# The experts' broadcast table of a gated cross-attention and mixture-of-experts kernel: built on GpSimd, or stored and reloaded by DMA

## The chip, the cores and the metric

The kernel runs on one core of a Trainium2 chip. The metric is the device time of one execution in microseconds; the median of three runs is given. Engines are called TensorE (PE), VectorE (DVE), ScalarE (ACT), GpSimd (POOL) and SyncE (SP, here it only issues DMAs).

## What is computed

Two blocks of a gated transformer decoder run in one launch, on `x` of 2 x 512 x 128 and a context `ctx` of 2 x 77 x 128, all float32:

```python
x = x + tanh(g_xattn[0]) * perceiver_attention(ctx, layernorm(x))   # 16 heads of 64, LN of both inputs
x = x + tanh(g_ffn[0])   * moe(layernorm(x))      # 64 experts, top 8, 64 slots each, and a shared expert
x = x + tanh(g_xattn[1]) * bidaf_attention(layernorm(x), ctx)
x = x + tanh(g_ffn[1])   * task_mlp(layernorm(x)) # weights mixed from 8 sets by a gate
```

The first line normalises `x` (twice over, folded into one root) and `ctx`, projects them to queries, keys and values, and runs softmax attention over 512 + 77 keys for each of the 16 heads. The second line routes each token to 8 of 64 experts. An expert takes its first 64 tokens only.

## The kernel before, in words

The 1024 tokens are 8 tiles of 128 rows: `xs` holds `x`, `cs` the context. Every engine has its own instruction list; semaphores order them, and an engine does its list strictly in order.

The start goes so. SyncE issues the loads: `xs` of the first batch, `cs`, the small parameters, `xs` of the second batch, `wx` and `wo` (the attention weights of the first pair of heads), then eleven later weights. VectorE measures the first batch and the context (`measure`) and normalises them (`normalise_first`, L756: four `ya`, two `cn`), each instruction raising `lat_normed`; then the same for the second batch. TensorE keeps its clock up with 12 idle products of `ones_f` (L1191), turns the four `ya` and the two `cn` (L1198, L1201), and projects keys and queries (`proj_k`, `proj_q`, L1216, L1235). ScalarE saves the turned tiles as `kvT`, then makes the first rounded copies of keys and queries, `kk` (L531) and `qq` (L538). Before those it waits for `pads` 6 (L519), as VectorE does before its own part (L804): the pads are the halves of `qlm`, `kk` and `ko` that must be 0 or 1.

GpSimd fills constants meanwhile, in this order: `ones_f`, `ident` and the mask; the six pads, three for each batch (L385, L386); `spread` by a memset of 128x8192 bf16 (L388); `before`, `ones_b`, `tokid`, `comb` by small memsets; a select over all of `spread` that writes a 1 where a column's block of 64 has the number of the row (L394); a select over `before`; eight small selects on `comb`; and counts by `iota` up to L417. After that it has nothing to do until the attention.

`spread` is a constant of 128 rows and 128 x 64 columns: row p is 1 in columns 64p to 64p+63, 0 elsewhere. The MoE stage multiplies slices of it with `valT` (L1502), so that one row of a table of slots is copied to 64 rows.

The attention is 16 units: 8 pairs of heads by 2 batches. Unit (i, b) computes its own scores, exponentials and values, and beside them the projections and row maxima of the unit after it. The first unit's projections stand ahead of the loop. For each next pair SyncE loads `wx` once unit (i, 1)'s V projection has read the old one (L318, a wait for `x_full`). GpSimd adds the exponentials (`psm`, L438, L446), and in the first unit of a pair it splits the new `wx` into `wqk_hi` and `wqk_lo` between two of these additions (L426, L429). TensorE reads them in the first projection of the next pair (L1217).

SyncE's list after the first loads is: the `wx` and `wo` loads of the loop, the stores of `ya` and `wgt` rows, the expert weights, the output. An `Order` object (`po`) counts an engine's own instructions, and `settle` waits for all that were marked.

Of the kernel before, what the change touches and what calls it, by code (L numbers as in the profile page):

```python
# [5 lines left out]
ALU = mybir.AluOpType  # L6
# [4 lines left out]
BF16 = mybir.dt.bfloat16  # L11

P = 128
# [40 lines left out]
def flamingo_block(nc, x_in, ctx_in, small_in, wqkv_in, wout_in, rw_in, wgu_in, wdn_in, wsgu_in, wsdn_in,  # L54
                   wqv_in, gw1_in, gw2_in, w1_in, tw1_in, w2_in, tw2_in, tb2_in, out):
    B, N, D = x_in.shape
    M = ctx_in.shape[1]
    TILES = N // P
# [26 lines left out]
    with ExitStack() as stack:  # L85
        def sb(name, shape, dt=F32):
            return stack.enter_context(nc.sbuf_tensor(name, shape, dt))
# [3 lines left out]
        def sem(name):  # L91
            if name not in sems:
                sems[name] = stack.enter_context(nc.semaphore(name))
            return sems[name]
# [2 lines left out]
        token_rows = nc.dram_tensor("rows", [T * P, D + E], F32).ap()  # L97
        rows_t = token_rows.rearrange("(t p) c -> p t c", p=P)

        psum = stack.enter_context(nc.psum_tensor("psum", [P, 8 * 512], F32))  # L100

        def bank(k, n=1):
# [26 lines left out]
        ones_b = sb("ones_b", [P, P], BF16)  # L129
        before = sb("before", [P, P], BF16)  # L130
        spread = sb("spread", [P, P * 64], BF16)
        slot_of = sb("slot_of", [P, 1])
        minus_slot = sb("minus_slot", [P, 1])
        slotsx = sb("slotsx", [P, CAP, EG], BF16)
# [153 lines left out]
        def over_pairs(eng, body):  # L288
            body(0, True, False)
            with eng.Fori(1, HP - 1) as i:  # L290
                body(i, False, False)
            body(HP - 1, False, True)
# [8 lines left out]
        def _(sp):  # L301
# [25 lines left out]
            for dst, src in later:  # L327
                name = {"wgu": "wgu_loaded", "wdn": "wdn_loaded"}.get(dst.name, "weights_loaded")
                sp.dma_start(dst[(slice(None),) * len(dst.shape)], src).then_inc(sem(name), 16)

            over_pairs(sp, pair)

            def load_blend(q, k):
# [24 lines left out]
            for k in range(T // 2):  # L358
                b, t = 2 * k // TILES, 2 * k % TILES
# [10 lines left out]
        def _(pool):  # L370
            po = Order(pool, sem("pool_self"))
# [8 lines left out]
                               base=0, pattern=[[-1, P]], channel_multiplier=1).then_inc(sem("consts"), 1)  # L380
            pool.affine_select(out=mask4[:, :, :], in_=mask4[:, :, :], compare_op=ALU.not_equal, fill=1.0,
                               base=0, pattern=[[-1, TILES], [0, P]], channel_multiplier=1).then_inc(sem("consts"), 1)
            for b in range(B):
                for t in (qlm[b], kk[b]):
                    pool.memset(t[:, :, :].bitcast(F32), 0.0).then_inc(sem("pads"), 1)  # L385
                pool.memset(ko[b][:, :, :].bitcast(F32), 1.0).then_inc(sem("pads"), 1)  # L386

            po.mark(pool.memset(spread[:, :], 0.0))  # L388
            po.mark(pool.memset(before[:, :], 1.0))
            po.mark(pool.memset(ones_b[:, :], 1.0))  # L390
            po.mark(pool.memset(tokid[:, :, :], 0.0))
            po.mark(pool.memset(comb[:, :], 0.0))
            po.settle()
            pool.affine_select(out=spread[:, :], in_=spread[:, :], compare_op=ALU.not_equal, fill=1.0,  # L394
                               base=0, pattern=[[-1, P], [0, 64]], channel_multiplier=1).then_inc(sem("consts2"), 1)
            pool.affine_select(out=before[:, :], in_=before[:, :], compare_op=ALU.is_gt, fill=0.0,
                               base=0, pattern=[[1, P]], channel_multiplier=-1).then_inc(sem("consts2"), 1)
            for q in range(NQ):
                po.mark(pool.affine_select(out=comb[:, :], in_=comb[:, :], compare_op=ALU.not_equal, fill=float(P),
                                           base=-QR * q, pattern=[[0, 1]], channel_multiplier=1))  # L400
                po.settle()
                po.mark(pool.affine_select(out=comb[:, :], in_=comb[:, :], compare_op=ALU.not_equal, fill=1.0,
                                           base=-QR * q - 1, pattern=[[0, 1]], channel_multiplier=1))
# [6 lines left out]
            po.settle()  # L410
            pool.iota(slotsx[:, :, :], pattern=[[1, CAP], [0, EG]], base=1, channel_multiplier=0,
                      allow_small_or_imprecise_dtypes=True).then_inc(sem("consts2"), 1)
            n = 3
            for sign, dst in ((1, slot_of), (-1, minus_slot)):
                for h in range(2):
                    pool.wait_ge(sem("consts2"), n)
# [1 line left out]
                              allow_small_or_imprecise_dtypes=True).then_inc(sem("consts2"), 1)  # L418
                    n += 1

            pool.wait_ge(sem("consts2"), 7)


            def split_weights(i):
# [313 lines left out]
        def _(dve):  # L738
# [202 lines left out]
            for k in range(2):  # L941
# [4 lines left out]
                for t in range(TILES * k, TILES * (k + 1)):  # L946
# [18 lines left out]
            dve.wait_ge(sem("queue_full"), 1)  # L965
            dve.scalar_tensor_tensor(out=val[:, :, :], in0=bank(7).rearrange("p (t e) -> p t e", e=E), scalar=1.0,
                                     in1=chosen[:, :, :], op0=ALU.add, op1=ALU.mult).then_inc(sem("val_ready"), 1)
            dve.wait_ge(sem("consts2"), 7)
            dve.wait_ge(sem("val_ready"), 1)
            vo.mark(dve.tensor_scalar(valb[:, :, :], val[:, :, :], CAP + 1.0, None, ALU.min))  # L970
            vo.settle()
# [214 lines left out]
        def _(pe):  # L1186
# [262 lines left out]
            keep_clock(5, 4)  # L1449
            pe.wait_ge(sem("chosen_ready"), 1)  # L1450
            pe.wait_ge(sem("lg_ready"), 2)
            pe.wait_ge(sem("consts2"), 7)
            ch = chosen[:, :, :].rearrange("p t e -> p (t e)")
            pe.matmul(bank(7), before[:, :], ch, start=True, stop=False)
            for s in range(1, T):
# [133 lines left out]
            for t in range(T):  # L1589
                b = t // TILES  # L1590
# [30 lines left out]
            for n, (left, right) in enumerate(((hqh, 1), (f3, 2), (hcT, 0))):  # L1621
# [7 lines left out]
                for t in range(T):  # L1629
                    b = t // TILES  # L1630
# [52 lines left out]
            for n in range(B * FC):  # L1683
                b, c = n // FC, n % FC
# [88 lines left out]
```

## Time and profile before

| | us |
|---|---|
| median of three runs | 516.46 (516.35 to 518.25) |
| the profiled execution | 517.7 |
| its span, first to last instruction | 515.7 |
| TensorE busy | 470.3 (91% of the span) |
| VectorE busy | 371.7 (72%) |
| ScalarE busy | 279.1 (54%) |
| GpSimd busy | 217.1 (42%) |
| mean granted clock of TensorE | 0.96 |

The profile shows one execution. A timeline row gives the start from the span's beginning, the duration, engine, line, operation, the tiles written and read, the shape, and in brackets how long the engine stood idle before it and what released it. The duration includes time in which the instruction has begun but can't go on. A merged row (x4) runs from the first start to the last end. The granted clock is a share of TensorE's full speed. "Landing" of a DMA is the time from its issue to the semaphore.

### The profile page before, as it was taken

To read this page: it belongs to the slowest core of one execution; us is meant where nothing else is said; L and a number is where in the kernel's file an instruction comes from. 1 tells how busy PE (TensorE), PEld (TensorE's weight loads), DVE (VectorE), ACT (ScalarE), POOL (GpSimd) and SP (SyncE) were. 2 spreads that over 40 slices of the span, in tenths; PEclk is the share of its full clock that TensorE was granted. 3 is DMA by queue.
4 is the path that set the end of the run, shared out by engine and by line. 5 is a ranking of instruction groups with operands and counts; after the bars stand their busy time and mean duration, and the time that the engine had idled before them with its cause. 6 is when DMAs were issued, how large, how long until landed. Compare 5 with 4: busy or idle time off the path is not lost.

```text
span 515.7 us, 7619 instructions
## 1 busy us (share of the span) xinstructions
PE 470.3 (91%) x2571; PEld 287.5 (56%) x2571; DVE 371.7 (72%) x582; ACT 279.1 (54%) x488; POOL 217.1 (42%) x150
## 2 busy tenths in 40 slices
PE   3198999999999999999999999994789999989897
PEld 3174555556555555555655554472356666577646
DVE  7977658788787878878878786688466875568641
ACT  1167657656755765775585573322247676637312
POOL 9922575466448438537735743002424422000000
PEclk8589999999999999999999999998679999999999
DMA  8000000000000000000000000013367788300001
GB/s 227 25 0 17 1 1 15 1 5 15 0 5 15 0 20 0 0 20 0 0 20 0 5 1 1 6 42 71 81 185 180 185 214 218 103 1 2 1 1 42
DMA packets 13899, 22.29 MB, mean 43 GB/s; under 512 B 2867, under 2 KB 9141, under 8 KB 13877
## 3 DMA queue, kind: packets, MB, share of 16 engines
q1 hardware_dynamic: 12341, 18.85, 13.4%
q0 software_dynamic: 1536, 3.15, 2.6%
q8 instruction: 14, 0.23, 0.2%
q14 instruction: 8, 0.07, 0.0%
HBM read 20.68 MB, written 1.31 MB: 43 GB/s over the span
## 4 chain that ended last, share of the span: by engine, by line
PE 75%; DVE 11%; ACT 5%; issue 4%; DMA 3%; POOL 1%; POOLq 0%; DVEq 0%
PE psum L1295 15%; PE psum L1283 10%; PE psum L1284 7%; PE psum L1261 6%; PE psum L1247 3%; PE psum L1511 3%; PE psum L1307 3%; PE psum L1315 3%; DMA xr<-rows,tok 2%; PE psum L1502 2%; PE psum L1217 2%; DVE cn L756 2%; PE psum L1534 2%; PE psum L1668 1%; PE psum L1702 1%
## 5 line engine op out<-in xcount | busy, mean ns | idle before, releaser
L524 ACT ACTIVATE pt<-psum 128x512 f32<-128x512 f32 (+1 forms) x160 | 92.6, 593 | 100.4 <-PE psum L1284 100.0
L825 DVE TENSOR_REDUCE nmax<-psum 128x1 f32<-128x589 f32 x128 | 95.8, 761 | 31.3 <-PE psum L1262 30.2
L446 POOL TENSOR_TENSOR psm<-psm,pt 128x1024 f32<-128x1024 f32 (+1 forms) x45 | 109.6, 2435 | 3.5
L438 POOL TENSOR_TENSOR psm<-pt 128x1024 f32<-128x1024 f32 x15 | 35.7, 2383 | 122.0 <-ACT pt L524 122.0
L1295 PE MATMUL psum<-pt,vv 128*64 128x512 f32 (+1 forms) x320 | 86.3, 618 | 0.0
L1283 PE MATMUL psum<-qq,kk 128*128 128x512 f32 (+1 forms) x160 | 73.5, 459 | 0.5 <-DVE qlm L831 0.5
L477 POOL DMA_INDIRECT xr<-rows,tok x32 | 31.3, 979 | 87.0 <-DVE tok L988 79.6
L1284 PE MATMUL psum<-qlm,ko 68*128 68x512 f32 (+1 forms) x160 | 63.5, 397 | 0.0
L844 DVE RECIPROCAL rsum<-psum 128x256 f32<-128x256 f32 x32 | 55.7, 1747 | 6.3 <-PE psum L1323 3.6
L1261 PE MATMUL psum<-kk,qq 128*128 128x512 f32 x128 | 55.2, 433 | 0.1
L1283 PEld LDWEIGHTS psum<-qq,kk 128*128 128x128 f32 (+1 forms) x160 | 28.8, 180 | 45.6 <-issue 39.8
L1005 DVE TENSOR_SCALAR give<-psum,slot_of 128x1024 fp32r<-128x1024 f32 x16 | 20.5, 1282 | 24.1 <-PE psum L1502 24.1
L1261 PEld LDWEIGHTS psum<-kk,qq 128*128 128x128 f32 x128 | 24.3, 190 | 16.9 <-DVE nmax L825 12.4
L831 DVE TENSOR_TENSOR qlm<-psum,mask 4x512 fp32r<-4x512 f32 x32 | 21.8, 682 | 14.1 <-PE psum L1273 14.1
L813 DVE TENSOR_TENSOR kk<-psum,kk 64x589 fp32r<-64x589 f32 x32 | 24.7, 771 | 9.0 <-ACT kk L531 8.5
L1191 PE MATMUL psum<-ones_f 128*128 128x128 f32 x210 | 29.5, 292 | 1.1 <-POOL ones_f L372 1.1
L1284 PEld LDWEIGHTS psum<-qlm,ko 68*128 68x128 f32 (+1 forms) x160 | 29.2, 182 | 2.3
L1191 PEld LDWEIGHTS psum<-ones_f 128*128 128x128 f32 x210 | 27.5, 206 | 2.8 <-issue 1.5
L819 DVE TENSOR_TENSOR qlm<-psum,qq 64x512 fp32r<-64x512 f32 x32 | 22.0, 688 | 7.5 <-ACT qq L538 7.0
L1262 PEld LDWEIGHTS psum<-kk,qq 128*128 128x128 f32 x128 | 24.4, 191 | 3.3
L1262 PE MATMUL psum<-kk,qq 128*128 128x78 f32 x128 | 25.7, 200 | 0.0
L1295 PEld LDWEIGHTS psum<-pt,vv 128*64 128x64 f32 (+1 forms) x320 | 15.9, 135 | 17.1 <-issue 12.9
(250 smaller groups left out, 822.2 us busy)
## 6 DMA issues: line engine op xcount, KB each, us to landing
wgu<-in_wgu_dram SPq DMA_DIRECT2D x8, 768.0 KB
tw<-in_tw_dram SPq DMA_DIRECT2D x16, 256.0 KB, 5.5
wdn<-in_wdn_dram SPq DMA_DIRECT2D x8, 384.0 KB, 4.0
wx<-in_wqkv_dram SPq DMA_DIRECT2D x8, 192.0 KB, 2.4
xs<-in_x_dram SPq DMA_DIRECT2D x2, 256.0 KB, 3.6
wo<-in_wout_dram SPq DMA_DIRECT2D x8, 64.0 KB, 1.8
w<-in_w_dram SPq DMA_DIRECT2D x2, 256.0 KB
rows<-ya SPq DMA_DIRECT2D x2, 256.0 KB, 2.3
```

Source lines behind the costliest of these rows:

```text
L438: pool.tensor_tensor(psm[b][:, :, :], pt[b][:, 0, :, :], pt[b][:, 1, :, :], ALU.add)\
L446: pool.tensor_tensor(psm[b][0:w, :, :], psm[b][0:w, :, :], pt[b][0:w, jt, :, :], ALU.add)\
L477: pool.indirect_dma_start(out=xr[g % 2][:, p, :], out_offset=None, in_=token_rows, in_offset=bass.IndirectOffsetOnAxis(ap=tok[g % 2][:, p: ...
L524: act.activation(pt[b][0:w, jt, h, :], sbank[h][0:w, :], ACT.Exp, scale=SCALE)\
L825: dve.tensor_reduce(nmax[:, b, r // TILES, r % TILES:r % TILES + 1], xb(c, j)[:, 0:KV], AX.X, ALU.max, negate=True).then_inc(sem("max_done ...
L844: dve.reciprocal(rsum[:, a:e], mb(i, c)[:, a:e]).then_inc(sem("recips"), 1)
L1191: pe.matmul(bank(k)[:, 0:P], ones_f[:, :], ones_f[:, :], start=True, stop=True)
L1261: pe.matmul(xb(c, j)[:, 0:N], qq[b][:, h, P * t:P * (t + 1)], kk[b][:, h, 0:N], start=True, stop=True)
L1262: pe.matmul(xb(c, j)[:, N:KVP], qq[b][:, h, P * t:P * (t + 1)], kk[b][:, h, N:KVP], start=True, stop=True).then_inc(sem("x_full"), 1)
L1283: pe.matmul(sbank[h][0:w, :], kk[b][:, h, P * jt:P * jt + w], qq[b][:, h, :], start=True, stop=False)
L1284: pe.matmul(sbank[h][0:w, :], ko[b][0:DH + TILES, h, P * jt:P * jt + w], qlm[b][0:DH + TILES, h, :], start=False, stop=True).then_inc(sem( ...
L1295: ins = pe.matmul(obank[DH * h:DH * (h + 1), :], vv[b][0:w, jt, DH * h:DH * (h + 1)], pt[b][0:w, jt, h, :], start=(jt == 0), stop=(jt == J ...
```

## The change

The table `spread` is no longer written by GpSimd. A scratch tensor `strips` in device memory is filled by three transfers on SyncE's queue, each behind a wait for the one before: zeros over 128 x 8192 elements from a new 128x512 tile `zeros_b` read 16 times over; then 64 ones at the head of each of 128 rows of pitch 129 x 64, which is where the diagonal blocks lie; then the whole as rows of 8192 into `spread`. They stand behind the first loads and ahead of the loop's. GpSimd writes `zeros_b` in place of the memset of `spread`, and the select over `spread` is gone. The pads of the second batch are filled after a wait for `lat_normed` 6, that is, after the six first normalising instructions; those of the first batch stay where they were. TensorE waits for the reloaded table before the routing. The counts of `consts2` fall by one.

```diff
--- before.py
+++ after.py
@@ -97,6 +97,10 @@
         token_rows = nc.dram_tensor("rows", [T * P, D + E], F32).ap()
         rows_t = token_rows.rearrange("(t p) c -> p t c", p=P)
 
+        strips = nc.dram_tensor("strips", [P * (P + 1) * 64], BF16).ap()
+        strip_rows = strips[0:P * P * 64].rearrange("(p c) -> p c", p=P)
+        strip_ones = strips.rearrange("(p c) -> p c", p=P)[:, 0:64]
+
         psum = stack.enter_context(nc.psum_tensor("psum", [P, 8 * 512], F32))
 
         def bank(k, n=1):
@@ -129,6 +133,7 @@
         ones_b = sb("ones_b", [P, P], BF16)
         before = sb("before", [P, P], BF16)
         spread = sb("spread", [P, P * 64], BF16)
+        zeros_b = sb("zeros_b", [P, 512], BF16)
         slot_of = sb("slot_of", [P, 1])
         minus_slot = sb("minus_slot", [P, 1])
         slotsx = sb("slotsx", [P, CAP, EG], BF16)
@@ -328,6 +333,14 @@
                 name = {"wgu": "wgu_loaded", "wdn": "wdn_loaded"}.get(dst.name, "weights_loaded")
                 sp.dma_start(dst[(slice(None),) * len(dst.shape)], src).then_inc(sem(name), 16)
 
+            sp.wait_ge(sem("spread_parts"), 2)
+            sp.dma_start(strip_rows.rearrange("p (n c) -> p n c", c=512),
+                         zeros_b[:, :].unsqueeze(1).broadcast_to([P, P // 8, 512])).then_inc(sem("strips_cleared"), 16)
+            sp.wait_ge(sem("strips_cleared"), 16)
+            sp.dma_start(strip_ones, ones_b[:, 0:64]).then_inc(sem("strips_marked"), 16)
+            sp.wait_ge(sem("strips_marked"), 16)
+            sp.dma_start(spread[:, :], strip_rows).then_inc(sem("spread_loaded"), 16)
+
             over_pairs(sp, pair)
 
             def load_blend(q, k):
@@ -380,19 +393,21 @@
                                base=0, pattern=[[-1, P]], channel_multiplier=1).then_inc(sem("consts"), 1)
             pool.affine_select(out=mask4[:, :, :], in_=mask4[:, :, :], compare_op=ALU.not_equal, fill=1.0,
                                base=0, pattern=[[-1, TILES], [0, P]], channel_multiplier=1).then_inc(sem("consts"), 1)
-            for b in range(B):
+            def fill_pads(b):
                 for t in (qlm[b], kk[b]):
                     pool.memset(t[:, :, :].bitcast(F32), 0.0).then_inc(sem("pads"), 1)
                 pool.memset(ko[b][:, :, :].bitcast(F32), 1.0).then_inc(sem("pads"), 1)
 
-            po.mark(pool.memset(spread[:, :], 0.0))
+            fill_pads(0)
+            pool.wait_ge(sem("lat_normed"), TILES + B)
+            fill_pads(1)
+
+            pool.memset(zeros_b[:, :], 0.0).then_inc(sem("spread_parts"), 1)
             po.mark(pool.memset(before[:, :], 1.0))
-            po.mark(pool.memset(ones_b[:, :], 1.0))
+            pool.memset(ones_b[:, :], 1.0).then_inc(sem("spread_parts"), 1)
             po.mark(pool.memset(tokid[:, :, :], 0.0))
             po.mark(pool.memset(comb[:, :], 0.0))
             po.settle()
-            pool.affine_select(out=spread[:, :], in_=spread[:, :], compare_op=ALU.not_equal, fill=1.0,
-                               base=0, pattern=[[-1, P], [0, 64]], channel_multiplier=1).then_inc(sem("consts2"), 1)
             pool.affine_select(out=before[:, :], in_=before[:, :], compare_op=ALU.is_gt, fill=0.0,
                                base=0, pattern=[[1, P]], channel_multiplier=-1).then_inc(sem("consts2"), 1)
             for q in range(NQ):
@@ -410,7 +425,7 @@
             po.settle()
             pool.iota(slotsx[:, :, :], pattern=[[1, CAP], [0, EG]], base=1, channel_multiplier=0,
                       allow_small_or_imprecise_dtypes=True).then_inc(sem("consts2"), 1)
-            n = 3
+            n = 2
             for sign, dst in ((1, slot_of), (-1, minus_slot)):
                 for h in range(2):
                     pool.wait_ge(sem("consts2"), n)
@@ -418,7 +433,7 @@
                               allow_small_or_imprecise_dtypes=True).then_inc(sem("consts2"), 1)
                     n += 1
 
-            pool.wait_ge(sem("consts2"), 7)
+            pool.wait_ge(sem("consts2"), 6)
 
 
             def split_weights(i):
@@ -965,7 +980,7 @@
             dve.wait_ge(sem("queue_full"), 1)
             dve.scalar_tensor_tensor(out=val[:, :, :], in0=bank(7).rearrange("p (t e) -> p t e", e=E), scalar=1.0,
                                      in1=chosen[:, :, :], op0=ALU.add, op1=ALU.mult).then_inc(sem("val_ready"), 1)
-            dve.wait_ge(sem("consts2"), 7)
+            dve.wait_ge(sem("consts2"), 6)
             dve.wait_ge(sem("val_ready"), 1)
             vo.mark(dve.tensor_scalar(valb[:, :, :], val[:, :, :], CAP + 1.0, None, ALU.min))
             vo.settle()
@@ -1449,7 +1464,9 @@
             keep_clock(5, 4)
             pe.wait_ge(sem("chosen_ready"), 1)
             pe.wait_ge(sem("lg_ready"), 2)
-            pe.wait_ge(sem("consts2"), 7)
+            pe.wait_ge(sem("consts2"), 6)
+            pe.wait_ge(sem("spread_parts"), 2)
+            pe.wait_ge(sem("spread_loaded"), 16)
             ch = chosen[:, :, :].rearrange("p t e -> p (t e)")
             pe.matmul(bank(7), before[:, :], ch, start=True, stop=False)
             for s in range(1, T):
```

## Rows read from the trace of the kernel before

**Rows 1.** The page, 40 slices: busy tenths of TensorE and GpSimd.
```profile
PE   3198999999999999999999999994789999989897
...
POOL 9922575466448438537735743002424422000000
```

**Rows 2.** Chain of waits, 0 to 50 us: start us, us, what.
```profile
5.97 9.81 issue
...
25.68 2.07 PE psum L1216 x2
```

**Rows 3.** Timeline of VectorE: start us, us, engine line operation out<-in count.
```profile
5.67 10.12 DVE L756 TENSOR_SCALAR ya<-xs,mv,rstd 128x128 f32<-128x128 f32 x1
...
16.49 0.34 DVE L756 TENSOR_SCALAR cn<-cs,mv,rstd 77x128 f32<-77x128 f32 x1
...
16.75 7.98 DVE L756 TENSOR_SCALAR cn<-cs,mv,rstd 77x128 f32<-77x128 f32 x1
...
26.50 1.12 DVE L756 TENSOR_SCALAR ya<-xs,mv,rstd 128x128 f32<-128x128 f32 x4
```

**Rows 4.** Timeline of GpSimd, the same columns.
```profile
4.68 1.07 POOL L386 MEMSET ko<- 128x1180 f32 x1
5.70 0.94 POOL L385 MEMSET qlm<- 128x1024 f32 x1
...
7.62 1.07 POOL L386 MEMSET ko<- 128x1180 f32 x1
8.64 6.91 POOL L388 MEMSET spread<- 128x8192 bf16 x1
15.51 0.19 POOL L389 MEMSET before<- 128x128 bf16 x1
...
16.61 8.04 POOL L394 TENSOR_SCALAR_AFFINE_SELECT spread<-spread 128x8192 bf16<-128x8192 bf16 x1
...
29.51 0.32 POOL L417 IOTA minus_slot<- 64x1 f32 x2
```

**Rows 5.** Windows: us, busy per engine (count), granted clock, DMA share, GB/s.
```profile
2.00:14.00 12.00, 4.06 (x22) 3.87 (x21) 10.26 (x15) 0.89 (x4) 12.00 (x9) 0.78 0.95 268
6.00:8.00 2.00, 0.06 (x1) 0.00 (x0) 2.00 (x2) 0.00 (x0) 2.00 (x3) 1.00 0.92 274
14.00:15.00 1.00, 0.00 (x0) 0.00 (x0) 1.00 (x2) 0.00 (x0) 1.00 (x1) 0.50 0.06 23
```

**Rows 6.** Timeline of TensorE, a projection later on.
```profile
39.33 1.10 PE L1216 MATMUL psum<-kvT,wx 128*128 128x512 f32 x2 [1.03 <-issue]
40.26 0.34 PE L1235 MATMUL psum<-kvT,wx 128*128 128x77 f32 x2
```

**Rows 7.** Timeline of ScalarE, the first copies of the attention.
```profile
28.19 1.34 ACT L531 ACTIVATE kk<-psum 64x589 fp32r<-64x589 f32 x2 [1.94 <-PE psum L1235]
29.69 1.21 ACT L538 ACTIVATE qq<-psum 64x512 fp32r<-64x512 f32 x2 [0.16 <-PE psum L1216]
```

**Rows 8.** DMA view of 338 to 346 us: GB/s of 40 slices; issues.
```profile
GB/s 0 0 0 0 0 0 0 0 0 0 0 0 61 305 292 292 282 80 0 0 0 0 0 0 0 0 0 246 289 294 287 192 3 0 0 0 0 0 0 0
...
rows<-ya SPq DMA_DIRECT2D x2, 256.0 KB, 2.3
```

**Rows 9.** DMA view of 351 to 355 us: GB/s of 40 slices; issues.
```profile
GB/s 0 0 0 0 0 0 0 0 0 0 0 0 0 0 0 64 228 233 223 218 212 225 215 197 179 125 118 138 177 241 318 351 307 205 225 246 307 246 287 307
...
rows<-wgt SPq DMA_DIRECT2D x1, 256.0 KB, 2.9
```

**Rows 10.** Timelines of SyncE's queue, GpSimd and TensorE around the next `wx`.
```profile
46.03 0.34 SPq L318 DMA_DIRECT2D wx<-in_wqkv_dram  x1
...
52.84 0.62 POOL L426 TENSOR_TENSOR wqk_hi<-wx,ones_f 128x256 fp32r<-128x256 f32 x1
...
65.51 2.37 POOL L438 TENSOR_TENSOR psm<-pt 128x1024 f32<-128x1024 f32 x1 [6.38 <-ACT pt L524]
...
57.50 0.50 PE L1217 MATMUL psum<-kv_hi,wqk_hi 128*128 128x512 f32 x1
```

## Prediction, made before the change was run

> **What bounds the kernel now.** I read four views in this order. The page's slices show TensorE busy nearly everywhere, except at the start: the first three slices (some 39 us) read 3, 1 and 9 tenths, while GpSimd reads 9, 9 and 2 [rows 1]. The change works in that place only, so the average over the run says nothing about it. The chain of waits over the first 50 us is the next view [rows 2]. It has 9.81 us under "issue" (time for which no releaser shows) from 5.97 on, and TensorE's first projection starts only at 25.68. The third view says why. VectorE's first `ya` instruction lasts 10.12 us and its second `cn` instruction 7.98 us, while the first `cn` took 0.34 us and four `ya` of the second batch took 1.12 us together [rows 3]. Beside them GpSimd writes without a gap: the pads of the second batch from 5.70, then `spread`'s memset from 8.64 for 6.91 us (to 15.55), and from 16.61 for 8.04 us the select over `spread` (to 24.65) [rows 4]. The first long VectorE instruction ends at 15.79, 0.24 us behind the memset; the second at 24.73, 0.08 us behind the select. So GpSimd's long writes hold VectorE's normalisation, and the whole kernel is queued behind that. The fourth view is the clock: TensorE's granted clock is 1.00 in 6 to 8 us and 0.50 (the lower of its two levels, 1.2 of 2.4 GHz) in 14 to 15, with 0.06 us of work in the first stretch and none in the second [rows 5]; the pair of matmuls of the first projection takes 2.07 us at that level [rows 2] and 1.10 us later at the higher one [rows 6].
>
> **The new start, step by step.** GpSimd writes three pads instead of six and then waits for `lat_normed` 6, which is the second `cn`. Its third memset ends at 4.68 + 1.07 = 5.75 [rows 4]. The first `ya` is already asking (5.67). It should end as it did before, 0.24 us behind the end of GpSimd's write: 5.99. From the end of that instruction to the end of a second `cn` that is not held the rows give 16.75 + 0.34 - 15.79 = 1.30 us [rows 3], so `cn` is done at 7.29 in place of 24.73: 17.44 us earlier.
>
> What stands behind it changes the sum. The pads of the second batch now follow: their three memsets took from 5.70 to 8.69, 2.99 us [rows 4], and with 0.06 us for the wait they end at 10.34. ScalarE's first copy of the attention, `kk` (L531), waits for all six pads. Its other condition is the first projection: `cn` 7.29, transposes and the `kvT` copies (from 24.73 to 25.68 before, 0.95 us, so 8.24), then 1.27 us of matmuls at the higher clock, 39.33 to 40.60 [rows 6]: 9.51. The pads come last. `kk` starts at 10.37 instead of 28.19 [rows 7]: 17.82 us earlier. So the move of the pads costs 0.8 us of what the shorter hold would give, and what TensorE's clock gives back in the first projection is hidden under them. One bit more comes behind `kk`: before, `qq` (L538) began 0.16 us late because TensorE was still at the second projection at half clock; now that ends at 9.51 + 1.10 = 10.61, while `kk` ends at 11.7. Sum so far 17.98 us.
>
> The one cost that I can't place exactly is the second batch's `ya` on VectorE. From the end of `cn` to the start of this `ya` (statistics, two copies, a root on ScalarE, a reciprocal) the rows give 26.50 - 24.73 = 1.77 us [rows 3], so it asks at 9.1, and GpSimd is then inside its run: three pads, `zeros_b`, `before`, `ones_b`, `tokid`, `comb`. Low end: the first `ya` gets through at the end of the pads, 10.6, the four end at 11.4, before VectorE's next step (`k_low`, which waits for `kk`, done at 11.7): no cost. High end: it gets through only when the run has ended, about 10.34 + 0.43 for `zeros_b` (512 of the 8192 columns that took 6.91 us) + 16.61 - 15.51 for the four small ones [rows 4] = 11.9, and the four end at 13.0: 1.3 us late, of which I take 0.3 us to be slack before the copy of `vv` (TensorE's V projection waits for `k_low`), so 1.0 us. The row nearest to it is mixed: the long hold let VectorE in at none of the ends of the three pads (6.64 to 8.69), but at 15.55 it did, with four small memsets still to come. I take 0.2 us, nearer to the row of 15.55, and keep 0 to 1.0. The Trainium skill (SBUF — State Buffer, Who interferes with whom) has it that whichever engine issues first keeps the shared ports for that instruction, and the other waits until it finishes. Read strictly, the first `ya` of the old kernel would have got in at 5.75 or 6.64, which this trace doesn't show: it ended at 15.79 [rows 3]; by that rule the term would be 0 and the sum 17.98.
>
> The rest of GpSimd's constants loses the memset (6.87 us) and the select (8.04 us) and gains `zeros_b`. The part from the end of the select to the last `iota` took 24.65 to 29.83 [rows 4]; it now ends near 17. Nobody wants it before GpSimd's own work on the attention, which had been waiting for ScalarE and comes at about 30 now, so it is hidden with some 12 us to spare. **Sum: 17.98 - 0.2 = 17.8 us.**
>
> **What SyncE's queue does with it.** The table now costs two transfers of 2.10 MB and a small one between them, each behind a wait on SyncE. All three are free only as long as what stands behind them is on time. The table's first reader stands with the experts, behind all 16 attention units, so that is no risk. The load of `wx` for the next pair is: it is queued on SyncE behind these waits and on the DMA engines behind the big load. Before, it was issued at 46.03 [rows 10]; 17.8 us earlier is 28.2. GpSimd wants it at 52.84 - 17.8 = 35.0 and makes `wqk` from it in two instructions, the first of 0.62 us, so some 1.4 us with the wait between them; TensorE wants `wqk` at 57.50 - 17.8 = 39.7 [rows 10]. GpSimd's next unit comes after 6.38 us of idle time [rows 10], so a `wx` that lands by 39.7 - 1.4 = 38.3 costs nothing; beyond that each us costs one.
>
> When does it land? The marks are made at about 11.3; the engines are full with the weights until 14 (95% busy at 268 GB/s from 2 to 14 us, 0.06 busy in the us after) [rows 5]. No store of this size is in the trace. The nearest rows: the `ya` rows go to device memory at 282 to 305 GB/s and land after 2.3 us, the 256-byte pieces of `wgt` at 212 to 233 GB/s and land after 2.9 us [rows 8, 9]. At 280 GB/s a big one takes 7.5 us, at 215 9.8 us. Clear: 14 + 7.5 + 0.9 to complete (2.3 us to land for `ya`'s 256 KB less 0.9 us of data leaves 1.4 us, some 0.5 us ahead of the data) = 22.4. Mark (128 pieces of 128 bytes): between the 1.4 us and the 2.9 us of `wgt`, I take 2.0: 24.4. Load: issue, 1.0 us, 7.5 us: 32.9, and `wx` behind it 0.7 + 0.9: 34.5. That is in time even for GpSimd. At 215 GB/s and 2.9 us for the mark it is 40.0, 1.7 us late. I take the first, as pieces of 1 KB and of 16 KB are nearer to the faster rows, and keep 0 to 1.7 us. The Trainium skill (DMA: Bandwidth & Descriptors, Anatomy of one DMA) gives about 2.0 us fixed plus bytes over 436 GB/s, an estimate of 6.8 us for each of the big ones; the rows here are slower while the engines are full, and by that page `wx` would never be late.
>
> **The rivals.** (A) The forecast: 17.8 us. The profiled execution took 517.7 us with a span of 515.7; it would become 499.9 with a span of 497.9. The median of the runs is 516.46, 1.2 us below the profiled one, so the forecast for the median is 516.46 - 17.8 = 498.7 us.
> (B) A late `wx`: a new wait of GpSimd on `wx`, and of TensorE on `wqk`, takes the place of the old hold. At the slow end of the rows it costs 1.7 us: 500.4. Against it speaks the 3.8 us between 34.5 and 38.3; for it, that a store of 2 MB is nowhere in the trace.
> (C) The hold only moves: `ya` of the second batch is let in at none of the short gaps and waits for the last `iota`, near 17, in place of 11.7. Then 5.3 us are lost: 504.0. For it speaks the 10.12 us row; against it four `ya` in 1.12 us at 26.50, while GpSimd was still at its small constants [rows 3, 4].
> (D) The change doesn't do what it says: VectorE waited for something else, and `cn` stays at 24.7. The pads then end at 27.8, still ahead of `kk` at 28.19, and the time is 516.5. The coincidence of two ends speaks against it.
> (E) Slower than before: SyncE's chain is so slow that `wx` decides. With 5.6 us of fixed parts it costs more than the gain and the 0.5% only when `wx` lands behind 38.3 + 17.8 + 2.6 = 58.7, so from (58.7 - 14 - 5.6) / 2 = 19.5 us for each big transfer, 107 GB/s. At 100 GB/s (21 us each) it would be 38.3 + 23.3: 23.3 - 17.8 = 5.5 us slower, 522.0. No row of a transfer on this queue is near that; that the source is one row of zeros read 16 times is not in the trace.
>
> **How the numbers follow.** Chances: A 0.74, B 0.14, C 0.08, D 0.02, E 0.02. About 0.5% (2.6 us) is what a measurement of this kernel can tell from no change. Faster has A, B and C, 0.96; same has D, 0.02; slower has E, 0.02. The range: below, the 0.2 us term can be zero, the pads can come at once, and TensorE at full clock can give back something in steps that I called hidden; as the three runs lie up to 1.8 us apart I go 1.7 us down, to 497.0. Above, 0.8 us more for VectorE and 1.7 us for `wx` make 501.2; with a part of the same doubt of the runs 501.8. C, D and E stay outside.
>
> **What the changed profile would show.** Right: first `ya` some 0.3 us long and over at 6.0; second `cn` over at 7.3; `kk` (L531) at 10.4, released by the last pad; granted clock 1.00 from the start; the sum decided at that point and all later lines shifted alike. `wx` issued at 28 and landed near 34.5 with no idle time of GpSimd in front of `wqk_hi` and none of TensorE in front of L1217. Wrong: an idle GpSimd before `wqk_hi` beyond 3.3 us (B), a `ya` of several us near 9 to 17 (C), a clock of 0.50 behind 10 us, or a SyncE issue of `wx` behind 29, which would say that the mark was late.

## The result, and the profile after

The changed kernel takes 499.76 us (median of four runs, 499.14 to 501.19); the kernel before took 516.4 beside it. The ratio is 0.9675, with a 95% interval of 0.9644 to 0.9706: faster by 16.8 us, between 15.2 and 18.4. The forecast was 498.7 us and 17.8 us of gain. In two of the experiments below (the gaps and the clock) one execution each was over 1.5% above the fastest of its kernel, a slower state of the chip; the medians and ratios leave it out. The profiled execution took 499.48 us with a span of 497.8, where 499.9 and 497.9 had been forecast.

The page of the changed kernel, three of its slice rows, against [rows 1]:

```profile
PE   7889999999999999999999999984799999899897
...
POOL 7254664574574484494394380003533332000000
PEclk9999999999999999999999999996599999999999
```

TensorE's first three slices read 7, 8 and 8 tenths in place of 3, 1 and 9, GpSimd's second slice 2 in place of 9, and the granted clock no longer falls at the start. Next the timeline of VectorE (start, us, engine, line, operation, tiles), against [rows 3]:

```profile
5.93 1.12 DVE L771 TENSOR_SCALAR ya<-xs,mv,rstd 128x128 f32<-128x128 f32 x4
...
7.15 0.60 DVE L771 TENSOR_SCALAR cn<-cs,mv,rstd 77x128 f32<-77x128 f32 x2
...
9.52 0.35 DVE L771 TENSOR_SCALAR ya<-xs,mv,rstd 128x128 f32<-128x128 f32 x1
...
9.78 1.18 DVE L771 TENSOR_SCALAR ya<-xs,mv,rstd 128x128 f32<-128x128 f32 x1
...
12.29 1.57 DVE L828 TENSOR_TENSOR kk<-psum,kk 64x589 fp32r<-64x589 f32 x2 [0.72 <-ACT kk L546]
```

The first `ya` is no longer held (four in 1.12 us), `cn` is over at 7.75. The second batch's first `ya` shows no hold (0.35 us from 9.52), its second took 1.18 us. GpSimd and ScalarE beside it, against [rows 4] and [rows 7]:

```profile
7.81 0.95 POOL L398 MEMSET qlm<- 128x1024 f32 x1 [2.06 <-DVE cn L771]
8.70 1.08 POOL L398 MEMSET kk<- 128x1180 f32 x1
9.73 1.16 POOL L399 MEMSET ko<- 128x1180 f32 x1
10.84 0.66 POOL L405 MEMSET zeros_b<- 128x512 bf16 x1
...
17.02 0.32 POOL L432 IOTA minus_slot<- 64x1 f32 x2
```

```profile
10.92 1.34 ACT L546 ACTIVATE kk<-psum 64x589 fp32r<-64x589 f32 x2 [1.65 <-POOL ko L399]
12.28 1.21 ACT L553 ACTIVATE qq<-psum 64x512 fp32r<-64x512 f32 x2
```

The last pad ends at 10.89 and releases `kk` at 10.92, as the row's releaser says; `qq` follows without a gap. The memset of `kk` ends at 9.78 and the first `ya` at 9.87, 0.09 us behind it; `ko` ends at 10.89 and the second `ya` at 10.96, 0.07 us behind. Both ends fit a `ya` that is let in when a memset ends, although these memsets follow each other without a gap. The queue of SyncE (issue times) and the DMA view (size of one, us from issue to landing) of 10 to 50 us:

```profile
11.89 0.63 SPq L337 DMA_DIRECT2D strips<-zeros_b  x1
19.89 0.34 SPq L340 DMA_DIRECT2D strips<-ones_b  x1
21.33 0.33 SPq L342 DMA_DIRECT2D spread<-strips  x1
28.64 0.33 SPq L323 DMA_DIRECT2D wx<-in_wqkv_dram  x1
```

```profile
strips<-zeros_b SPq DMA_DIRECT2D x1, 2048.0 KB, 8.0
spread<-strips SPq DMA_DIRECT2D x1, 2048.0 KB, 9.6
wx<-in_wqkv_dram SPq DMA_DIRECT2D x1, 192.0 KB, 2.8
strips<-ones_b SPq DMA_DIRECT2D x1, 16.0 KB, 1.4
```

The table is in place at 21.33 + 9.6 = 30.9 and `wx` at 28.64 + 2.8 = 31.4, 4 us ahead of GpSimd's use of it. A window of the changed kernel (columns as in [rows 5]) shows the rate of the clear, with the last weights beside it at first:

```profile
12.00:18.00 6.00, 5.38 (x39) 4.65 (x37) 4.95 (x7) 5.88 (x11) 3.79 (x18) 1.00 1.04 357
```

One more reading decides how all the times below are to be compared. The first store of `ya` rows marks the end of the attention, the last store of the output the end of the kernel. These are the stores of both kernels, the kernel before first (line, count, duration of an issue, first and last start):

```profile
L343 SPq DMA_DIRECT2D rows<-ya x2: 372/378/383, 339.6 to 342.5; - x2
...
L361 SPq DMA_DIRECT2D out_dram<-res x4: 372/390/407, 508.1 to 513.5; - x4
```

```profile
L356 SPq DMA_DIRECT2D rows<-ya x2: 366/374/382, 322.2 to 325.1; - x2
...
L374 SPq DMA_DIRECT2D out_dram<-res x4: 372/390/407, 490.2 to 495.6; - x4
```

To the end of the attention the change gains 339.6 - 322.2 = 17.4 us. From there to the first output it is 168.5 us before and 168.0 after. In a second profile of the changed kernel, below, the attention ends at 322.1 and the first output at 488.7, so that part took 166.6 us. Over all the profiles here it lies between 166.1 and 168.5 us. The change touches nothing in it, but TensorE's granted clock differs there. The same window in the two profiles of the changed kernel, the first one first:

```profile
346.00:358.00 12.00, 8.64 (x51) 3.87 (x50) 5.88 (x8) 4.21 (x8) 5.10 (x5) 0.50 0.38 107
```

```profile
346.00:358.00 12.00, 6.78 (x58) 3.22 (x60) 5.90 (x9) 5.89 (x10) 6.88 (x6) 0.93 0.35 115
```

Over the 166 us behind the attention the mean granted clock is 0.96 in the three profiles in which this part took 166.1 to 166.6 us, and 0.93 or 0.94 in the eight in which it took 167.5 to 168.5. Differences of one or two microseconds are therefore read at the end of the attention, not from the total; and even there the clock has to be looked at, as the next experiment shows.

### The profile page after: what moved, and what is told of

Same layout as the page of the kernel before. It is cut to its first block, busy times and chain, and to the rows that moved or that the text cites. A ratio compares the mean times of both kernels' runs of the same rounds, so it can differ in the third digit from the quotient of the medians.

```text
span 497.8 us, 7621 instructions
## 1 busy us (share of the span) xinstructions
PE 469.4 (94%) x2571; PEld 286.1 (57%) x2571; DVE 355.5 (71%) x582; ACT 279.0 (56%) x488; POOL 202.6 (41%) x149
## 4 chain that ended last, share of the span: by engine, by line
PE 76%; DVE 10%; ACT 6%; DMA 3%; issue 2%; POOL 2%; POOLq 0%; DVEq 0%
PE psum L1310 16%; PE psum L1298 10%; PE psum L1299 7%; PE psum L1276 6%; PE psum L1262 3%; PE psum L1528 3%; PE psum L1322 3%; PE psum L1330 3%; DMA xr<-rows,tok 2%; PE psum L1232 2%; PE psum L1519 2%; PE psum L1551 2%; PE psum L1685 1%; PE psum L1719 1%; PE psum L1706 1%
```

## The experiments

**The pads alone.** `spread` stays on GpSimd, right behind the moved pads.

```diff
-            for b in range(B):
...
+            fill_pads(0)
+            pool.wait_ge(sem("lat_normed"), TILES + B)
+            fill_pads(1)
             po.mark(pool.memset(spread[:, :], 0.0))
```

> The move of the second batch's pads alone: `spread` is still written by GpSimd, right behind them. My theory (GpSimd's long writes hold VectorE's normalising instructions): the first six are free as in the changed kernel, `cn` over at 7.7 and `kk` at 10.9, but the second batch's `ya` meets the memset of `spread` from 10.9 to 17.8; `k_low` starts near 18.2 in place of 12.3, so 5.9 us of the gain are lost: about 505.7 us. Rival (what counts is how much GpSimd has to do, not where): nothing is gained, 516 us. Rival (the hold is only ever one instruction, and the second batch is through before the memset begins): 500 us.

Measured: 507.21 us, ratio 0.9813 (0.9782 to 0.9845). VectorE and GpSimd:

```profile
10.89 7.02 DVE L760 TENSOR_SCALAR ya<-xs,mv,rstd 128x128 f32<-128x128 f32 x1
```

```profile
10.77 7.06 POOL L392 MEMSET spread<- 128x8192 bf16 x1
```

ScalarE:

```profile
23.03 0.60 ACT L548 ACTIVATE vv<-psum 128x512 f32<-128x512 f32 x1 [3.77 <-PE psum L1251]
```

The fourth `ya` of the second batch waits out the memset, and `k_low` starts at 17.99, close to the 18.2 expected: 5.7 us behind the changed kernel's 12.29. At the end of the attention (331.4) this kernel is 9.2 us behind, not 5.9. Two things make up the rest. TensorE had nothing to do meanwhile, its granted clock is 0.58 in 16 to 24 us, and ScalarE's copy of `vv` waits for the V projection until 23.03, where the changed kernel makes it at 15.37: 7.7 us behind. That stays so for some 280 us. The last 1.5 us come at 306 to 310 us, near the end of the attention, where the granted clock fell in this profile and not in the changed kernel's (at the same place of the work, here the first row, there the second):

```profile
304.00:308.00 4.00, 4.00 (x12) 1.09 (x13) 0.88 (x2) 1.20 (x2) 0.70 (x4) 0.75 0.00 0
```

```profile
296.00:300.00 4.00, 3.65 (x14) 1.46 (x15) 1.62 (x3) 1.38 (x3) 0.92 (x5) 1.00 0.00 0
```

What let the clock fall there is not shown; nothing of the edit is in that place. So 7.7 us are the price of leaving the table on GpSimd. The rival that nothing is gained falls, and so does the one that the second batch is through in time.

**The table alone.** The three transfers, with all six pads at their old place.

```diff
             fill_pads(0)
-            pool.wait_ge(sem("lat_normed"), TILES + B)
             fill_pads(1)
```

> The table by DMA alone: all six pads stay ahead of the normalisation. My theory as predicted (a VectorE instruction is let in only at the end of a run of long writes): first `ya` held to 9.4 or 10.2, `cn` over at 10.7 to 11.5, `kk` at 12.9 to 13.7 in place of 10.9: about 502.3 us. Rival (each hold lasts for one GpSimd instruction): `cn` near 8.7, `kk` near 10.9, about 499.8 us. Rival (the DMA does nothing by itself): 516 us.

Measured: 501.34 us, ratio 0.9698 (0.9665 to 0.973). VectorE, GpSimd and ScalarE:

```profile
5.93 3.46 DVE L770 TENSOR_SCALAR ya<-xs,mv,rstd 128x128 f32<-128x128 f32 x1
```

```profile
7.62 1.07 POOL L399 MEMSET ko<- 128x1180 f32 x1
8.64 0.51 POOL L404 MEMSET zeros_b<- 128x512 bf16 x1
9.11 0.19 POOL L405 MEMSET before<- 128x128 bf16 x1
```

```profile
14.37 1.34 ACT L545 ACTIVATE kk<-psum 64x589 fp32r<-64x589 f32 x2 [2.08 <-PE psum L1249]
```

The first `ya` is held until 9.39. It gets in at none of the ends of the three pads. Its end is 0.24 us behind that of `zeros_b` (9.15), and 0.09 us behind that of the small memset of `before` (9.30). In the kernel before the same holds: 15.79 is 0.24 us behind `spread` and 0.09 us behind `before` (15.51 + 0.19, [rows 4]). Where a `ya` or `cn` is held for one instruction of GpSimd, it ends 0.07 to 0.09 us behind that one in these traces (the first of two, if two get in), so the long hold too probably ended with `before` and not with the long memset ahead of it. `kk` starts at 14.37, 0.7 us behind my upper figure, since the clock was at 0.50 in 8 to 12 us and TensorE now comes last. At the end of the attention (326.8) it is 12.8 us ahead of the kernel before and 4.6 behind the changed one. So neither part gives the whole: the table alone gives 12.8 of 17.4 us, the pads alone 8.2 (9.7 without the fall of the clock at 306 us).

**Pieces.** The kernel before, with the memset and the select of `spread` each cut in 8.

```diff
-            po.mark(pool.memset(spread[:, :], 0.0))
+            for k in range(8):
+                po.mark(pool.memset(spread[:, 1024 * k:1024 * (k + 1)], 0.0))
...
+            for k in range(8):
+                piece = spread[:, 1024 * k:1024 * (k + 1)]
+                pool.affine_select(out=piece, in_=piece, compare_op=ALU.not_equal, fill=1.0, base=-16 * k,
+                                   pattern=[[-1, 16], [0, 64]], channel_multiplier=1).then_inc(sem("consts2"), 1)
```

> The kernel before with the memset of `spread` and the select each cut into 8 pieces of 1024 columns, nothing else. Theory that the hold lasts for a run of writes without a gap: the first `ya` is still held to about 15.8, `cn` to about 25, 516 us or a little more for the extra starts. Rival (one hold, one instruction; the long hold is the length of the memset): each of the ten normalising instructions waits for at most a piece of 0.9 to 1.0 us, `cn` over near 11.5, `kk` near 13.8: about 502 us.

Measured: 510.96 us, ratio 0.9878 (0.9843 to 0.9913), between the two. VectorE:

```profile
5.72 10.34 DVE L759 TENSOR_SCALAR ya<-xs,mv,rstd 128x128 f32<-128x128 f32 x1
...
17.04 1.17 DVE L759 TENSOR_SCALAR cn<-cs,mv,rstd 77x128 f32<-77x128 f32 x1
...
20.31 1.18 DVE L759 TENSOR_SCALAR ya<-xs,mv,rstd 128x128 f32<-128x128 f32 x1
```

GpSimd:

```profile
14.90 0.94 POOL L389 MEMSET spread<- 128x1024 bf16 x1
15.79 0.19 POOL L390 MEMSET before<- 128x128 bf16 x1
...
20.27 1.14 POOL L397 TENSOR_SCALAR_AFFINE_SELECT spread<-spread 128x1024 bf16<-128x1024 bf16 x1
21.37 1.14 POOL L397 TENSOR_SCALAR_AFFINE_SELECT spread<-spread 128x1024 bf16<-128x1024 bf16 x1
```

Each theory holds for one stretch. Through three pads and eight memset pieces, eleven instructions back to back, the first `ya` gets no turn: 10.34 us, about as long as with one big memset, and again it ends 0.09 us behind `before` (15.98). Among the selects the engines take turns: three of the four `ya` wait for one piece each (1.18 us beside 1.14), and the second `cn` takes 1.17 us in place of 7.98. The gain of this kernel is the select's hold. That it is the operation which makes the difference is not shown: the selects also begin behind a wait of GpSimd (`settle`), and so do the pads of the second batch in the changed kernel, memsets back to back between which `ya` did get in.

**Gaps.** The same, with GpSimd waiting for its own semaphore behind each pad and each memset piece.

```diff
                 po.mark(pool.memset(spread[:, 1024 * k:1024 * (k + 1)], 0.0))
+                po.settle()
```

> The kernel with 8 pieces once more, now with a semaphore wait of GpSimd behind each pad and each memset piece, which leaves a gap of some 0.1 us between two writes. Theory (a run of memsets without a gap keeps VectorE out; a gap lets it in): the first `ya` gets in at the first gap, near 5.9 to 6.8, and each further one waits for at most one piece; `cn` over near 11 to 12, `kk` near 13 to 14.5: about 502 us in place of 511. Rival (memsets keep VectorE out whatever the gap): 511 us or 1 us more.

Measured: 503.03 us (501.0 to 506.22, three runs), ratio 0.9735 (0.9684 to 0.9786). VectorE, then GpSimd:

```profile
5.84 0.35 DVE L762 TENSOR_SCALAR ya<-xs,mv,rstd 128x128 f32<-128x128 f32 x1
...
6.10 1.05 DVE L762 TENSOR_SCALAR ya<-xs,mv,rstd 128x128 f32<-128x128 f32 x1
...
7.14 1.18 DVE L762 TENSOR_SCALAR ya<-xs,mv,rstd 128x128 f32<-128x128 f32 x1
```

```profile
6.04 1.03 POOL L385 MEMSET qlm<- 128x1024 f32 x1
...
7.13 1.11 POOL L385 MEMSET kk<- 128x1180 f32 x1
```

Now the two engines take turns, one memset for one or two instructions of VectorE. `cn` is over at 9.5, `kk` starts at 12.72, and the attention ends at 325.8: 13.8 us of the 17.4 are had with all of GpSimd's work still there. So in this order of work the same writing with a wait between its pieces no longer holds VectorE for more than one piece; the amount of writing is not what held it.

**The table last.** No DMA: GpSimd writes `spread` behind all else and behind the second batch's `ya`.

```diff
             pool.wait_ge(sem("consts2"), 6)
+            pool.wait_ge(sem("lat_normed"), 2 * TILES + B)
+            po.mark(pool.memset(spread[:, :], 0.0))
+            po.settle()
+            pool.affine_select(out=spread[:, :], in_=spread[:, :], compare_op=ALU.not_equal, fill=1.0,
+                               base=0, pattern=[[-1, P], [0, 64]], channel_multiplier=1).then_inc(sem("consts2"), 1)
```

> No DMA: `spread` is written by GpSimd as before, but behind the pads of the second batch, all its other constants and the second batch's `ya`. Theory: the start is that of the changed kernel, `kk` at 10.9; the memset runs from 16.7 to 23.6 and the select to 31.7, where VectorE has seven small SBUF to SBUF instructions for the context (near 22.6): if those are held, 1 us by the memset and up to 8 us by the select are lost, 501 to 509 us; GpSimd's first addition comes at 31.7 in place of 30.5, hidden. Rival (the DMA is what brings the gain): 510 us or more.

Measured: 509.19 us, ratio 0.9857 (0.9824 to 0.989). `kk` starts at 10.90, as in the changed kernel (10.92). VectorE later on:

```profile
23.99 8.06 DVE L922 TENSOR_SCALAR ctxv<-ctxT,small 128x77 f32<-128x77 f32 x1
```

GpSimd:

```profile
24.02 7.98 POOL L426 TENSOR_SCALAR_AFFINE_SELECT spread<-spread 128x8192 bf16<-128x8192 bf16 x1
```

The select ran from 24.02 to 32.00, and a VectorE instruction for 77 columns, placed there as filler between two steps of the attention, took 8.06 us. The attention ends at 331.4, 9.2 us behind the changed kernel. The upper figure holds. So making the table later on GpSimd, in one piece, only moves the hold: at this place too a short VectorE instruction stands in its way. That is what the three transfers spare, since GpSimd had the time for the work itself. A later place in pieces with waits was not tried. The rival's time (510 or more) is almost met, but the trace names the other cause.

**More stores ahead of `wx`.** This prices the rival of a late `wx`.

```diff
             sp.dma_start(spread[:, :], strip_rows).then_inc(sem("spread_loaded"), 16)
+            for k in range(2):
+                sp.dma_start(more[k].rearrange("(p n c) -> p n c", p=P, c=512),
+                             zeros_b[:, :].unsqueeze(1).broadcast_to([P, P // 8, 512])).then_inc(sem("more_stored"), 16)
```

> The changed kernel with two more stores of 2.1 MB of zeros to other scratch tensors, queued on SyncE behind the load of `spread` and ahead of `wx`, with no wait of SyncE between. It prices the rival of a late `wx`. Theory: transfers of one queue are served in order, each store takes about 6 us at 355 GB/s, `wx` lands near 43 in place of 31.4; TensorE wants `wqk` at 40.1, so `wx` may land by 38.6; 4.8 us are lost, about 504.6 us. Rival (a later small load is served beside the stores): 499.8 us, no difference.

Measured: 506.97 us, ratio 0.9836 (0.9785 to 0.9888); 7.4 us behind the changed kernel at the end of the attention (329.6). GpSimd, TensorE and a window (columns as in [rows 5]):

```profile
43.44 0.61 POOL L446 TENSOR_TENSOR wqk_hi<-wx,ones_f 128x256 fp32r<-128x256 f32 x1 [6.54 <-DMA wx<-in_wqkv_dram]
```

```profile
45.00 0.77 PE L1237 MATMUL psum<-kv_hi,wqk_hi 128*128 128x512 f32 x1 [3.52 <-POOL wqk_lo L449]
```

```profile
44.00:48.00 4.00, 3.00 (x8) 1.81 (x10) 0.68 (x1) 0.97 (x2) 3.78 (x4) 0.59 0.01 2
```

`wx` lands at 43.4, 11.2 us after its issue at 32.2, behind the stores and not beside them. TensorE's projection starts at 45.00 in place of 40.08, 4.9 us late (4.8 expected). The other 2.5 us are new: after 3.52 us of idle time TensorE's granted clock is 0.59 in 44 to 48 and 0.56 in 48 to 52 us, and ScalarE's copies fall from 5.7 us behind the changed kernel (at 47.0) to 7.4 (at 50.7), where they stay. A microsecond of waiting here costs one and a half.

**The clock.** The kernel before, with idle products of TensorE in VectorE's two long waits.

```diff
+            keep_clock(22)
             for t in range(TILES):
                 pe.wait_ge(sem("lat_normed"), t + 1)
...
+                if b:
+                    keep_clock(18, 0)
                 pe.wait_ge(sem("lat_normed"), TILES + b + 1)
```

> The kernel before with 22 more idle products of TensorE ahead of the first turned `ya` and 18 ahead of the second `cn`, so that TensorE has work during VectorE's two long waits. It prices the clock's share by itself. Theory (the normalisation decides, the clock adds only what the first projections lose at half clock): granted clock 1.00 until the first projection, which takes 1.27 us in place of 2.41; `kk` starts 1.1 us and `qq` 1.2 us earlier: 1.2 us faster than the kernel before (516.4), 515.2 us. Rival (a good part of the 17 us is the clock): 510 us or less.

Measured: 515.85 us (median of eleven), ratio 0.9981 (0.9952 to 1.0009), which can't be told from no change. ScalarE, and a window (columns as in [rows 5]):

```profile
26.99 1.34 ACT L531 ACTIVATE kk<-psum 64x589 fp32r<-64x589 f32 x2 [0.74 <-PE psum L1238]
```

```profile
28.00:30.00 2.00, 2.00 (x9) 1.55 (x8) 1.57 (x3) 1.59 (x4) 1.53 (x5) 0.50 0.00 0
```

`kk` starts 1.2 us earlier, but the clock falls again behind the first projection (the second takes 1.92 us), and the attention ends at 339.2, 0.4 us earlier. So this kernel does not have the full clock throughout, and prices it only up to `kk`. The two main traces bound the rest: from the end of `cn` to `kk` it took 28.19 - 24.73 = 3.46 us before and 10.92 - 7.75 = 3.17 after, and from `qq` on the two kernels stay 17.4 us apart to the end of the attention. The clock's share in the 17.4 us is a few tenths; the 1.2 us that it could give at `kk` are hidden under the pads.

**The pads one step later still.** The pads of the second batch go behind that batch's `ya`, and are waited for only ahead of that batch's own `kk`.

```diff
-            pool.wait_ge(sem("lat_normed"), TILES + B)
+            pool.wait_ge(sem("lat_normed"), 2 * TILES + B)
...
-            act.wait_ge(sem("pads"), 3 * B)
+            act.wait_ge(sem("pads"), 3)
...
+                if isinstance(i, int) and i == 0 and c == 1 and h == 0:
+                    act.wait_ge(sem("pads"), 3 * B)
```

The same two edits are made on VectorE.

> The changed kernel with the second batch's pads one step later (behind the second batch's `ya`, `lat_normed` 10) and waited for only ahead of that batch's own `kk`; the first unit waits for the first three pads. Theory (in the changed kernel the pads, over at 10.89, decide when `kk` starts, and they hold the second `ya` of the second batch for 1.2 us): `ya` over at 10.6, `kk` starts at 10.0 with the projection's end, `k_low` at 11.4 in place of 12.3: 0.9 us faster than the changed kernel, 498.9 us. Rival (something else, the chain through ScalarE's copies, comes last by then): no difference.

> The changed kernel once more, for comparison with the runs beside it: 499.8 us as in its first runs.

Measured on the same chip: 498.70 us (498.39 to 499.52, five runs), and 499.97 us (497.99 to 501.95, six runs) for the changed kernel. Against the kernel before the ratios are 0.9642 (0.9619 to 0.9665) and 0.9673 (0.9645 to 0.9701). ScalarE of the new version:

```profile
9.83 1.34 ACT L548 ACTIVATE kk<-psum 64x589 fp32r<-64x589 f32 x2 [0.80 <-PE psum L1254]
```

`kk` now starts at 9.83, released by the projection and no longer by the pads, and the attention ends at 321.3, 0.9 us earlier than in the two profiles of the changed kernel (322.1 and 322.2). In this profile `xs` landed 0.2 us earlier and `cn` was over at 7.51 in place of 7.70 and 7.75, so 0.7 us of it belong to the edit. The intervals of the times overlap, so the trace shows this gain and the times don't.

## Why the prediction was right, and where it was not

- **What bounded the start.** Right. VectorE's normalisation was held by GpSimd's writes, and both parts of the change are needed to remove it: the fourth `ya` of the second batch is held 7.02 us with the pads alone, the first `ya` 3.46 us with the table alone.
- **`cn` over at 7.29.** Measured 7.75. The term of 1.30 us was undersized (from the end of the first `ya`, 5.93 + 0.35, to the end of `cn` it was 1.47), and VectorE's first statistics began 0.26 us later, as `xs` landed later.
- **How the hold ends.** The prediction read the end at 15.79 as 0.24 us behind the long memset, and let `ya` in there. It is also 0.09 us behind `before`, which fits the other rows better. For the first `ya` it made no difference: it began at 5.93, when GpSimd's third pad had ended (5.75), and waited for nothing.
- **The pads, and not the projection, release `kk`.** Right, with the trace's own releaser, and the run with the pads one step later confirms it. At 10.92 in place of 10.37 it carries the 0.46 us of `cn` on, and the three memsets took 0.09 us more than before. The 17.82 us of this step were 28.19 - 10.92 = 17.27.
- **The 0.16 us of `qq`.** Right: 12.28 stands 17.41 us before the old start. With the end of the attention at 17.4 us, all that the change gives is in place here.
- **The second batch's `ya` costs 0.2 us.** It cost nothing (`k_low` waited 0.72 us for `kk`). I had it let in at the end of the pads at the earliest; the first one was over at 9.87, before the last pad, and all four at 11.57.
- **GpSimd's other constants are hidden.** Right: over at 17.34, first addition at 30.50.
- **The big transfers.** Mis-sized, and not all one way. I took 280 GB/s from the stores of `ya`; the rows show 357 for the clear. It was over at 19.9, not 22.4, and the mark took 1.4 us, not 2.0. The load took 9.6 us, not 8.5. But `wx` landed 0.5 us behind it and not 1.6, at 31.4 in place of 34.5. The slack to 38.3 was 6.9 us and not 3.8; the threshold itself fits the run with more stores (43.4 - 4.9 = 38.5). "Each us costs one" was too low: it was 7.4 us for 4.9.
- **The sum.** 17.8 us forecast, 17.4 at the end of the attention. The start alone missed by 0.57 us (17.98 forecast, 17.41 measured at `qq`); that the 0.2 us taken off for `ya` never came hid a part of it by luck. The span's 17.9 hides the rest, because the part behind the attention happened to be 0.5 us shorter. The median of 499.76 is 1.1 us above the forecast: part is the 0.4 us, the rest lies within the 2.4 us by which that part behind the attention varies with the granted clock. The range had allowed for the scatter of the runs, without its cause.
- **The rule of the Trainium skill** (SBUF — State Buffer, Who interferes with whom), that whichever of the two engines issues first keeps the shared ports for its instruction and the other waits until that is finished: the selects behave so (1.18 us beside 1.14), and so do the memsets of the second batch's pads in the changed kernel (1.18 us beside 1.16), but not the run of memsets from 5.70 on (10.34 us over eleven of them).
- **Its figure for a transfer** (the Trainium skill, DMA: Bandwidth & Descriptors, Anatomy of one DMA, fitted there to DMAs issued from GpSimd, while these come from SyncE), 2.0 us and bytes over 436 GB/s, an estimate of 6.8 us for a big one: both took longer, 8.0 us for the clear, which shared the engines with the last weights, and 9.6 us for the load. The conclusion drawn from it, that `wx` is never late, held here.

What stays open: why the pads at 5.70 to 8.69 let in nothing, while the same pads at 7.81 to 10.89 in the changed kernel let `ya` in between two of them. GpSimd had come from a wait just before in the second case, as it had before the selects and in every gap of the run with gaps; in the first case its last wait lay at 1.93, five instructions before the pad at 5.70. No run separates this from other differences, such as the moment at which VectorE begins to ask, or shows why the small memset of `before` seems to end the long hold.

## What to carry to other kernels

When a short VectorE instruction takes microseconds, look at what GpSimd is writing beside it: long constants on GpSimd belong behind the first VectorE work that the kernel waits for, or on DMA, and if they must stay, a semaphore wait between the pieces let VectorE in here (13.8 of the 17.4 us). What takes the place of a removed wait must be looked for at once: here the moved pads released `kk`, and splitting their wait by batch gave a little more. A load that is queued behind big transfers has a deadline; compute it, and count the fall of TensorE's clock in the price of missing it.

## What the runs showed of the hardware that was not expected

- Eleven GpSimd memsets of about 1 us back to back kept a VectorE `tensor_scalar` out for 10.34 us; with a semaphore wait behind each they took turns with it. Eight selects back to back, and three pads begun behind a wait, took turns with it without waits between them.
- While a store of 2.1 MB from one 1 KB row per partition read 16 times was under way, with the last weights at first, the engines moved 357 GB/s over 12 to 18 us, faster than the stores of 256 KB in the kernel before (282 to 305 GB/s in [rows 8]).
- After 3.52 us of idle time TensorE ran at a mean granted clock of 0.59 and 0.56 in the two stretches of 4 us from 44 to 52 us, and a wait of 4.9 us cost 7.4 us.
- The part of the kernel behind the attention, untouched, took 166.1 to 168.5 us from profile to profile, and the granted clock went with it: a mean of 0.96 where it took 166.6 us or less, 0.93 or 0.94 where it took 167.5 or more.
